# Feed-forward weights in DRAM by partition: one transfer for each third matrix instead of two

### What is the reference?

```python
def _swiglu(x, w1, w2, w3):                 # w1, w2: (128, 1365), w3: (1365, 128)
    a = x @ w1
    return a * jax.nn.sigmoid(a) * (x @ w2) @ w3
...
masked = jnp.where(chosen > 0, gate_out, NEG)     # top 4 of 16 experts of each token
weights = jax.nn.softmax(masked, axis=-1) * chosen
out = _swiglu(x, sw1, sw2, sw3)                   # the shared expert
for e in range(16):
    out = out + _swiglu(x, w1[e], w2[e], w3[e]) * weights[..., e:e + 1]
```

### What was edited?

The host lays each third matrix out as 128 rows of 1408 numbers: row p holds the 128 numbers of hidden row p, then those of hidden row 128 + p, and so on through 11 tiles; the 43 rows missing from the last tile are zeros. `load_down` then issues one DMA of 128 rows of 5632 bytes, where it issued one of 1280 pieces of 512 bytes and one of 85 pieces of 512 bytes. All waits and increments of `down_in` go from 32 to 16. The bytes of a matrix grow from 682.5 KB to 704 KB. The layout is made on the host, outside the launch. The matmuls are as they were; they don't read the zeros.

```diff
             def load_down(p, x, a3):
-                full = (HT - 1) * 128
-                sp.dma_start(w3[p][x][:, 0:HT - 1, :], a3[0:full, :].rearrange("(t p) d -> p t d", p=128))\
-                    .then_inc(sem(f"down_in{p}{x}"), 16)
-                sp.dma_start(w3[p][x][0:H_LAST, HT - 1, :], a3[full:H3, :]).then_inc(sem(f"down_in{p}{x}"), 16)
+                sp.dma_start(w3[p][x][:, :, :].rearrange("p t d -> p (t d)"), a3).then_inc(sem(f"down_in{p}{x}"), 16)
...
             def down_weights(e):
-                return w3_in[bass.ds(e, 1), :, :].rearrange("e h d -> (e h) d")
+                return w3_in[bass.ds(e, 1), :, :].rearrange("e p h -> p (e h)")
...
-                        sp.sem_inc(sem(f"down_in{p}{x}"), 32)
+                        sp.sem_inc(sem(f"down_in{p}{x}"), 16)
...
-                    pe.wait_ge(sem("down_in00"), 32)
+                    pe.wait_ge(sem("down_in00"), 16)
...
-                    pe.wait_ge(sem(f"down_in{p}{x}"), 32 * (uses + (p == 0 and x == 0)))
+                    pe.wait_ge(sem(f"down_in{p}{x}"), 16 * (uses + (p == 0 and x == 0)))
...
+    def by_partition(w):
+        tall = np.zeros((w.shape[0], HT * 128, C), np.float32)
+        tall[:, 0:H3, :] = w
+        return tall.reshape(w.shape[0], HT, 128, C).transpose(0, 2, 1, 3).reshape(w.shape[0], 128, HT * C)
...
-        "sw1": a["L3_ffn_sw1"], "sw2": a["L3_ffn_sw2"], "sw3": a["L3_ffn_sw3"],
-        "w1": a["L3_ffn_w1"], "w2": a["L3_ffn_w2"], "w3": a["L3_ffn_w3"],
+        "sw1": a["L3_ffn_sw1"], "sw2": a["L3_ffn_sw2"], "sw3": by_partition(a["L3_ffn_sw3"][None])[0],
+        "w1": a["L3_ffn_w1"], "w2": a["L3_ffn_w2"], "w3": by_partition(a["L3_ffn_w3"]),
```

### What did one profiled run look like?

The page is one execution under the profiler, slowest core; times in us unless marked ns, Lnnn a source line. Parts: engine busy times, 40 slices in busy tenths (PEclk is TensorE's granted clock), DMA queues, the critical chain, the costliest instruction groups (busy, mean ns, idle before and its releaser), DMA issues.

```text
span 390.3 us, 14474 instructions
## 1 busy us (share of the span) xinstructions
PE 366.5 (94%) x5883; PEld 283.7 (73%) x5883; DVE 183.5 (47%) x565; ACT 112.3 (29%) x216; POOL 32.0 (8%) x88
## 2 busy tenths in 40 slices
PE   8989899998999979998999699999999999999995
PEld 3537656784475556653469599999999999999994
DVE  2682755335684665779423123433333433333332
ACT  2500527434304633151212122222222222222220
POOL 7404000000000000000770000000000000000000
PEclk9999999999998999999999989999999999999998
DMA  8693001440000000003994760283670887306600
GB/s 307 229 185 61 0 2 28 160 139 0 0 2 2 2 2 1 2 0 105 367 367 150 223 223 7 59 284 109 213 238 13 262 271 267 90 7 222 223 2 29
DMA packets 39809, 47.33 MB, mean 121 GB/s; under 512 B 1725, under 2 KB 33642, under 8 KB 39658
## 3 DMA queue, kind: packets, MB, share of 16 engines
q1 hardware_dynamic: 39130, 45.81, 37.5%
q0 software_dynamic: 512, 1.12, 0.8%
q10 hardware_dynamic: 144, 0.09, 0.2%
HBM read 42.55 MB, written 4.47 MB: 120 GB/s over the span
## 4 chain that ended last, share of the span: by engine, by line
PE 71%; DVE 13%; DMA 4%; POOL 4%; issue 3%; ACT 2%; SPq 1%; POOLq 0%; DVEq 0%; ACTq 0%
PE bank L1176 25%; PE bank L1195 12%; PE bank L809 4%; PE bank L799 4%; POOL sorted_rows L598 4%; PE bank L881 3%; PE bank L610 2%; PE bank L695 2%; DVE late_room L1720 2%; DMA late_room<-in_w 2%; DMA sorted_rows<-token_rows,row_no 2%; PE bank L718 1%; PE bank L707 1%; PE bank L1138 1%; PE bank L1139 1%
## 5 line engine op out<-in xcount | busy, mean ns | idle before, releaser
L1948 DVE TENSOR_TENSOR shared_room<-bank,shared_room 128x512 f32<-128x512 f32 (+1 forms) x63 | 40.7, 647 | 64.5 <-PE bank L1176 64.5
L1176 PE MATMUL bank<-shared_room,late_room 128*64 128x64 f32 x1936 | 60.0, 225 | 4.1 <-DMA late_room<-in_w 3.6
L1176 PEld LDWEIGHTS bank<-shared_room,late_room 128*64 128x64 f32 x1936 | 59.4, 141 | 5.4 <-issue 5.4
L1371 ACT ACTIVATE shared_room<-bank 128x512 f32<-128x512 f32 (+1 forms) x63 | 35.4, 562 | 71.4 <-PE bank L1176 71.4
L1176 PE MATMUL bank<-shared_room,w 128*64 128x64 f32 x1760 | 53.1, 222 | 0.0
L1176 PEld LDWEIGHTS bank<-shared_room,w 128*64 128x64 f32 x1760 | 52.7, 138 | 0.2 <-issue 0.2
L610 PE MATMUL bank<-ones_bf 128*128 128x512 bf16 x144 | 35.1, 387 | 1.4 <-POOL ones_bf L518 1.4
L1956 DVE SCALAR_TENSOR_TENSOR ye_lo<-bank,slot_weight,ye_hi 128x128 fp32r<-128x128 f32 x21 | 7.4, 350 | 57.2 <-ACT ye_hi L1375 57.2
L1195 PEld LDWEIGHTS bank<-late_room,shared_room 128*64 128x64 f32 (+1 forms) x484 | 26.4, 137 | 4.0 <-issue 4.0
L1195 PE MATMUL bank<-late_room,shared_room 128*64 128x128 f32 (+1 forms) x484 | 29.1, 275 | 0.0
L1375 ACT ACTIVATE ye_hi<-bank,slot_weight 128x128 fp32r<-128x128 f32 x21 | 7.7, 368 | 73.4 <-PE bank L1195 73.4
(11 more groups left out here) (372 smaller groups left out, 448.7 us busy)
## 6 DMA issues: line engine op xcount, KB each, us to landing
late_room<-in_w SPq DMA_DIRECT2D x16, 682.5 KB, 5.4
w<-in_w SPq DMA_DIRECT2D x16, 682.5 KB, 5.3
late_room<-in_w SPq DMA_DIRECT2D x8, 640.0 KB
w<-in_w SPq DMA_DIRECT2D x8, 640.0 KB
sorted_rows<-blank SPq DMA_DIRECT2D x1, 3014.0 KB, 18.5
shared_room<-in_experts SPq DMA_DIRECT2D x8, 257.0 KB, 5.8
l<-in_l SPq DMA_DIRECT2D x1, 1422.0 KB, 8.7
w<-in_sw SPq DMA_DIRECT2D x2, 682.5 KB
```

What stands on the lines that cost most here:

```text
L1176: last = mm(bank[b][r:r + HALF, to:to + HALF], w[p][x][:, 128 * t + r:128 * t + r + HALF], xe[:, p, HALF * x:HALF * x + HALF], start=True, ...
L1371: nc.scalar.activation(silu[:, slot, 0:n], bank[slot][:, 0:n], ACT.Silu)\
L1948: tt(he[:, p, t0:t1, :].rearrange("p t s -> p (t s)"), bank[2 + slot][:, 0:n], silu[:, slot, 0:n], ALU.mult).then_inc(sem("he_ready"), 1)
```

### What were the times without the change?

| | us |
|---|---|
| median of 3 runs | 391.82 |
| lowest, highest | 389.33, 392.64 |
| the profiled execution's own time | 392.03 |
| its span, first to last instruction | 390.3 |
| TensorE busy in the span | 366.5 (94%) |
| mean granted TensorE clock | 0.988 |

### What did the forecast say?

The prediction took TensorE to bound the kernel, with one large DMA wait, 3.57 us before step 2. An earlier last indirect write gives 1.5, the clock 1.6: 3.1 us off 392.03 makes 388.9; 80% range 387.3 to 392.6.

### Faster or slower?

Run time went down by 0.71%.

The changed kernel takes 388.57 us (median of 20 runs, 386.93 to 392.06), the kernel before 391.99 us in the same rounds (20 runs, 388.99 to 393.95). The ratio is 0.9929, with a 95% interval of 0.9902 to 0.9956: 0.7% faster. The forecast was 388.9.

The account below looks back on a forecast made before the run.

Parts of the forecast that it names:

- gate: Landing of GpSimd's last indirect write at 210.44 us, which SP awaits before starting step 2's w1 and w2.
- What bounds the kernel: TensorE, busy 366.5 of 390.3 us; the place before and in step 2 costs 3.57 + 1.60 = 5.17 us.
- Part 1: SP's second issue per third matrix goes, counted as nothing; filling the 196 us hole saves 0.33 us of queue time.
- Part 2: Third matrices in long rows move at 388 instead of 338 GB/s: 0.21 us each, 0.84 for the shared stage's four.
- Part 3: Shared stage's queue end: without the 85-row transfer it empties at 208.45 instead of about 210.4 us.
- Part 4: Last indirect write lands between 0 and 3.1 us earlier; the middle taken, 208.9 us, a gain of 1.5.
- Part 5: Step 2's load still takes 7.13 us; TensorE's wait falls from 3.57 to 2.07, the clock holds, 1.60 us more.
- Rival B: Last indirect write doesn't land earlier, its 6.16 us being GpSimd's own lead: 392.0 us; chance 0.22, shared with another case.
- C: Last indirect write lands at 207.3, step 2's wait shrinks to 0.5 us, clock holds: 4.7 us gained, 387.3; chance 0.12.
- Rival A: Clock still falls to 0.50 behind the shorter wait before step 2; only 1.5 us won, 390.5 us; chance 0.20.
- Part 6: Waits of 16 instead of 32, the smaller SP program and the shared w3, costed at nothing.
- D: Long rows start slowly in the shared stage, queue loses 2.8 us, last indirect write later: 393.0 us and more; chance 0.08.

Follow-up runs that it names:

- even, but short: Changed kernel with each padded third matrix in the old row order, one transfer of 1408 pieces of 512 bytes: 390.83 us, ratio 0.9975.
- the shared stage's half alone: Kernel before, with long rows only for the four third matrices loaded in the shared stage; the loop keeps short pieces: 390.71 us, ratio 0.9959.
- the loop's half alone: Kernel before, with long rows only for the third matrices loaded in the loop; the shared stage keeps short pieces: 392.23 us, ratio 1.0002.
- the uneven one: Changed kernel with rows of 5120 bytes for ten tiles and the 85 short pieces in a second transfer: 388.65 us, ratio 0.9930.

### Why was the prediction right?

The forecast of 388.9 us met 388.57, and the chain that it named (emptier queue, earlier gate, shorter wait, clock) is the one that the runs show. The sum inside it came out partly by luck: the largest term of the queue was wrong, a term was missing behind the gate, and the clock was counted whole.

**What bounds the kernel.** Right. 3.8 of the 4.3 us between the two profiled spans are at the one place that was named, and the half of the change that leaves the shared stage alone gives nothing (1.0002).

**Part 1, SP's issues.** Right: L422 takes 0.33 us in the loop, and the hole is filled. No run has the shorter issue by itself; the filled hole without long rows (even, but short) did not move the gate.

**Part 2, the transfer.** Right in kind: with long rows the engines move 411 GB/s at 189 to 196 us, with short pieces 355, and 344 when these come in one even transfer. It is the term that was too small, because part 3 had taken its credit.

**Part 3, the uneven end.** Wrong, and the step of the prediction that failed. Of the 3.1 us by which the queue was to end earlier, it gave 1.9 to the removal of the tail of 85 rows. Removing the tail alone moved neither the queue (961 thousand bytes after 206 us for 951) nor the write (6.65 us); keeping it with long rows gave the full gain (5.17 us, 0.9930). The queue ended at 208.7 us and not at 207.3, some 1.7 us earlier and not 3.1, and all of it came with the long rows. The arithmetic spread the bytes left after 206 us evenly over 16 engines and took the difference for the tail's. A share that thins out tells that some engines end later; it doesn't tell why.

**Part 4, the gate.** The sign right, the size a little high: 1.5 us forecast. The three profiles of the changed kernel have 5.11, 4.77 and 4.87 us from issue to landing, and the shared stage's half alone 4.92; the kernel before and the loop's half alone have 6.16 and 6.19. That is 1.3 us on average. The 1.5 was the middle between 0 and 3.1, not worked out from the queue's end, so it did not suffer from part 3: here the number was luck. Rival B was right about the greater part of the lead (3.7 us are the write's own), and C, which needed 3.1 us, was out of reach: the loads' part was 2.5.

**Part 5, behind the gate.** Two steps. That the load would still take 7.13 us: behind the gate it took 5.69 to 7.13 us, 5.69 to 7.01 with long rows and 6.15 to 7.13 with short pieces in the shared stage. Step 2 begins 2.73 us earlier in the profile after: 1.19 from the gate, 0.11 from SP's steps and 1.44 from this term, which the sum had at nothing (TensorE itself comes 0.45 us earlier, hence 2.28 us less waiting). In the two other profiles of the changed kernel the load takes 6.54 and 6.58 us and the wait is 1.8 and 2.0 us, near the 2.07 forecast.

That the clock holds behind a short wait: it held in three profiles of the changed kernel, as forecast, but the reason given was wrong. It was the 2.19 us wait before L1015, behind which the clock stayed at 1.00. In the profile of the changed kernel the same wait, as long, is followed by a fall:

```profile
145.54 0.73 PE L1012 MATMUL bank<-l,late_room 128*128 128x128 f32 x4 [2.19 <-DVE late_room L1742]
```
```profile
146.00:148.00 2.00, 2.00 (x8) 0.81 (x7) 1.59 (x8) 0.30 (x1) 0.00 (x0) 0.53 0.00 0
148.00:150.00 2.00, 2.00 (x7) 0.74 (x6) 1.83 (x9) 0.00 (x0) 0.00 (x0) 0.62 0.01 4
```

Of the 14 profiles, 11 have this fall, and three, that of the kernel before among them, do not. Before step 2 the clock fell behind 2.06 us (shared stage alone) and 2.13 us (the uneven one), and did not behind 2.18 us (even, but short) or 2.90 us (loop alone). So the length of the wait alone doesn't decide. It does seem to matter: counting waits and stops around step 2, none of the seven profiles with 1.3 to 2.01 us has the fall, three of the five with 2.06 to 2.90 have it, and so have both with more than 3 us. With one profile for most kernels that is a sign, not a proof. And 6 of 20 runs of the changed kernel have the low mean clock, 20 of 31 of the kernel before. By the medians of the two kinds, 0.36 x 390.10 + 0.64 x 392.27 = 391.5 us before and 0.70 x 388.09 + 0.30 x 391.25 = 389.0 after. Had only the mix changed, it would be 0.70 x 390.10 + 0.30 x 392.27 = 390.8. So by this estimate 0.7 us of the 2.5 come from fewer runs of the lower kind and the rest from the gain within each kind, where the forecast had 1.6 and 1.5. (With all 99 runs of before beside the experiments, 34 of them of the higher kind, and all 32 of the changed kernel, 22 of them, the same sum gives 0.9 and 1.4.) Rival A wasn't another outcome but a third of the runs.

**Part 6 and D.** No slow start of long rows inside the shared stage: 411 GB/s at 189 to 196 us. Nor did longer pieces ahead of it hold the last write: it landed 5.1 us after its issue and not 6.2.

**What stays open.** Why the load of step 2 takes between 5.7 and 7.1 us; why 8 of 12 runs of the shared stage's half alone are of the lower kind; why short pieces kept the queue full for 1.7 us more, where their rate and the hole give 1.2; what the runs of the kernel before with a mean clock of 0.985 or less lose; and what stops TensorE after 123 products when that load is issued earlier. No version beat the changed kernel by more than the measurement tells.

### What carries over to other kernels?

A weight matrix whose rows are far shorter than what a partition receives can be laid out by partition on the host; here the engines moved 355 GB/s in the stretch with pieces of 512 bytes and 411 with rows of 5632 bytes in their place. In a kernel bound by TensorE that is worth only what a wait at the end of a full queue gives back, so look for the transfer that is small, needed soon and issued last (here the indirect write), and read its time from issue to landing before and after. And keep small loads that are needed soon ahead of big ones in one queue: with 68.5 KB of rows behind two weight loads, TensorE waited in 9 steps for 7.3 us in all, and the kernel was 1% slower.

### What did the runs show of the hardware?

A wait of TensorE of about 2 us may or may not be followed by a stretch at half clock: the same wait of 2.19 to 2.20 us was in 11 of 14 profiles and was not in three. A fall at step 2 made its 176 products 1.55 us longer (6.90 for 5.35). Runs with the low mean clock are 2.2 to 3.2 us longer in the median (392.27 against 390.10, and 391.25 against 388.09), which is more than that one fall, and what the rest is isn't shown. The mean granted clock of each run tells the two kinds apart where the times alone look like scatter.

The last indirect write of GpSimd took 3.7 us from issue to landing with nearly idle engines, 4.8 to 5.2 beside loads in long rows and 6.2 to 6.7 beside loads in short pieces. Issuing a load earlier, into TensorE's previous step, brought a stop of 0.39 to 2.58 us inside that step, at a place with no wait in the program, in four kernels, and none in a fifth, whose load was issued at 211.4 us, just when the packet of the instruction queue moved.
